# Second attention: maxima products in pairs of row groups, scores over all 128 rows, layout copies at other slots

**Profile.** One profiled execution on the slowest core, in us unless ns is written; L12 is line 12 of the kernel. 1 busy time (PEld: TensorE's weight loads), 2 busy tenths in 40 slices (PEclk: granted clock), 3 DMA queues, 4 the chain that ended last, 5 costly groups with the idle time before them and its releaser, 6 DMA issues. The chain is left out here.

```text
span 2412.8 us, 46061 instructions; the slowest of 8 cores (2395.6 to 2412.8 us)
## 1 busy us (share of the span) xinstructions
PE 2109.1 (87%) x15663; PEld 1307.1 (54%) x15663; DVE 1611.1 (67%) x3990; ACT 1358.4 (56%) x3013; POOL 1147.8 (48%) x1039
## 2 busy tenths in 40 slices
PE   7799999358999999999999999999386996899993
PEld 3677777145555555555555555555145554455542
DVE  4688888356778777787877778785234662678842
ACT  2688888112666666666666666666122552366661
POOL 3112120001999999889999999999202003000000
PEclk9899999556999999999999999999675996699995
DMA  5222221202112112021211212010303000122101
GB/s 173 39 50 51 42 49 29 40 18 56 40 27 67 40 54 53 18 75 26 71 37 54 53 41 67 17 54 13 100 6 69 1 1 16 23 28 32 26 19 27
DMA packets 101009, 102.61 MB, mean 43 GB/s; under 512 B 71287, under 2 KB 89496, under 8 KB 97768
## 3 DMA queue, kind: packets, MB, share of 16 engines
q1 hardware_dynamic: 100776, 99.67, 18.3%
HBM read 44.37 MB, written 26.63 MB: 29 GB/s over the span
## 5 line engine op out<-in xcount | busy, mean ns | idle before, releaser
L1574 DVE TENSOR_REDUCE a_part_max<-a_psM 128x1 f32<-128x448 f32 (+1 forms) x1600 | 983.8, 673 | 302.4 <-PE a_psM L1440 301.9
L1547 ACT ACTIVATE a_prob<-a_psS 128x448 f32<-128x448 f32 (+1 forms) x1800 | 821.4, 540 | 363.5 <-PE a_psS L1454 358.5
L1440 PE MATMUL a_psM<-a_KS,a_QS 96*128 96x448 f32 (+1 forms) x1792 | 660.8, 391 | 25.5 <-DVE a_part_max L1574 13.3
L1454 PE MATMUL a_psS<-a_QS,a_KS 97*128 97x448 f32 (+1 forms) x1800 | 672.8, 391 | 10.2 <-DMA a_QS<-a_neg 3.8
L1348 POOL TENSOR_TENSOR a_sums<-a_sums,a_prob 128x448 f32<-128x448 f32 x448 | 522.1, 1165 | 64.2
L1348 POOL TENSOR_TENSOR a_sums<-a_prob 128x448 f32<-128x448 f32 x448 | 510.3, 1158 | 33.5 <-ACT a_prob L1547 33.5
L1454 PEld LDWEIGHTS a_psS<-a_QS,a_KS 97*128 97x128 f32 x1800 | 337.8, 190 | 267.2 <-ACT a_prob L1547 142.9
L1440 PEld LDWEIGHTS a_psM<-a_KS,a_QS 96*128 96x128 f32 (+1 forms) x1792 | 335.0, 191 | 118.0 <-DVE a_part_max L1574 75.5
L1469 PE MATMUL a_psO<-a_prob,a_V 128*32 128x448 f32 (+1 forms) x3456 | 397.7, 542 | 0.0
L525 ACT ACTIVATE na_S<-na_S,na_low 112x280 f32<-112x280 f32 x448 | 223.3, 523 | 40.2 <-DVE na_low L557 37.9
L459 PE MATMUL na_psT<-ident,na_S 112*100 112x112 f32 (+1 forms) x1344 | 201.2, 262 | 15.2 <-ACT na_probT L513 12.5
(11 more groups left out here) (290 smaller groups left out, 1898.0 us busy)
## 6 DMA issues: line engine op xcount, KB each, us to landing
scratch_a_part<-a_O SPq DMA_DIRECT2D x56, 224.0 KB
a_sides<-scratch_a_part SPq DMA_DIRECT2D x8, 1568.0 KB, 7.4
scratch_na_qk<-room SPq DMA_DIRECT2D x14, 448.0 KB, 2.9
na_QS<-scratch_na_qk SPq DMA_DIRECT2D x64, 98.0 KB
na_KS<-scratch_na_qk SPq DMA_DIRECT2D x64, 98.0 KB
a_KS<-a_k_hi SPq DMA_DIRECT2D x16, 392.0 KB
a_QS<-a_q_hi SPq DMA_DIRECT2D x16, 392.0 KB
scratch_a_den<-a_D SPq DMA_DIRECT2D x224, 1.8 KB
```

Of the source, the lines that this page charges most:

```text
L1440: mm = pe.matmul(psM[0:QC, bank + i, 0:KB], QS[u % qk.bufs][SPLIT_ROWS, QC * c:QC * (c + 1)], KS[u % qk.bufs][SPLIT_ROWS, KB * kb:KB * (kb ...
L1454: pe.matmul(psS[:, n % RING, 0:TB], KS[u % qk.bufs][r, P * c:P * (c + 1)], QS[u % qk.bufs][r, TB * s:TB * (s + 1)], start=True, stop=True) ...
L1547: act.activation(prob[:, n % PROBS, :], psS[:, n % RING, 0:TB], ACT.Exp, scale=scale).then_inc(exp_done, 1)
L1574: dve.tensor_reduce(part_max[0:QC, seg[0] % 2, at:at + len(pairs)], psM[0:QC, bank:bank + len(pairs), 0:KB], AX.X, ALU.max).then_inc(item_ ...
```

**Starting point.**

| what | value |
|---|---|
| time, median of 2 runs | 2463.02 us (2424.82 and 2501.22) |
| time of the profiled execution | 2414.63 us |
| its span, slowest core (all cores) | 2412.8 us (2395.6 to 2412.8) |
| granted TensorE clock, all cores | 0.902 to 0.913 of full speed |
| PE, DVE, ACT, POOL busy over the span | 87%, 67%, 56%, 48% |
| first and last maxima product of the second attention | about 2064 and 2326 us |

**Reference program.**

```python
qkv = (x @ qkv_w.T).reshape(B, N, 3, H, D).transpose(2, 0, 3, 1, 4)   # H = 8, D = C // H = 8
q, k, v = (qkv[0], qkv[1], qkv[2])
attn = jnp.einsum('bhnd,bhmd->bhnm', q, k) * scale
attn = jax.nn.softmax(attn, axis=-1)
out = jnp.einsum('bhnm,bhmd->bhnd', attn, v)
```

**Patch.** Only for heads of 8 channels: the three parts stand on rows 0 to 23 instead of 0, 32 and 64, and a second copy of them on rows 32 to 55. The two products of one item of maxima read the first and the second copy in turn, so they lie in different row groups of the array. The queries of the maxima have tiles of their own (`QM`); those of the scores (`QS`) have the parts on rows 0 to 23, the maxima on row 24 and zeros up to row 127, and the scores contract all 128 rows. A head takes 15 layout copies instead of 6 (6 of keys, 6 and 3 of queries). They are issued in three parts of five at the slots 19, 28 and 44 of a head instead of all at slot 4; those of head 1 come before the first row load. The clears of the operands change with the layout.

```diff
-SPLIT_ROWS, MAX_ROW = slice(0, 96), 96
+class Operand:
+    def __init__(self, first, between, parts, hd):
+        self.first, self.between, self.parts = first, between, parts
+        self.products = slice(first, first + between * (parts - 1) + hd)
+        self.shifted = slice(first, first + between * parts + 1)
+        self.shift = first + between * parts
...
+        self.for_scores = Operand(0, hd, 3, hd)
+        self.for_maxima = [self.for_scores] if hd == COL else [self.for_scores, Operand(COL, hd, 3, hd)]
+        top = self.for_scores.shift + 1 if hd == COL else P
+        self.score_rows = slice(0, top)
+        self.QS = [sb(f"QS{i}", [top, self.QW], F32R) for i in range(self.bufs)]
+        self.KS = [sb(f"KS{i}", [top, NPAD], F32R) for i in range(self.bufs)]
+        self.QM = self.QS if hd == COL else [sb(f"QM{i}", [2 * COL, self.QW], F32R) for i in range(self.bufs)]
+        self.layout_count = 6 if hd == COL else 15
...
-        for r, part in zip((0, 32, 64), (self.hi, self.lo, self.hi) if x else (self.hi, self.hi, self.lo)):
-            yield dst[r:r + self.hd, 0:n].bitcast(F32), part[x][at, :].bitcast(F32)
+        held = [((self.KS if x else self.QM)[i], operand) for operand in self.for_maxima]
+        if self.QM is not self.QS and not x:
+            held.append((self.QS[i], self.for_scores))
+        for dst, operand in held:
+            for k, part in enumerate((self.hi, self.lo, self.hi) if x else (self.hi, self.hi, self.lo)):
+                r = operand.first + operand.between * k
+                yield dst[r:r + self.hd, 0:n].bitcast(F32), part[x][at, :].bitcast(F32)
...
-            clears = [(x[0:MAX_ROW, :].bitcast(F32), 0.0) for x in qk.QS]
-            clears += [(x[0:MAX_ROW + 1, :].bitcast(F32), 0.0) for x in qk.KS]
-        clears += [(x[MAX_ROW:MAX_ROW + 1, 0:N].bitcast(F32), 1.0) for x in qk.KS]
+            clears = [(x[:, N:NPAD].bitcast(F32), 0.0) for x in qk.KS]
+            clears += [(x[:, 0:N].bitcast(F32), 1.0) for x in qk.KS]
+            clears += [(x[:].bitcast(F32), 0.0) for x in qk.QS]
...
-        for k, after in enumerate((40, 65, 90) if APART else (4, 4, 4)):
-            layout_at = max(NCH * steps * (u - qk.bufs + 1), 0) + after
+        for k, after in enumerate((40, 65, 90) if APART else (19, 28, 44)):
+            first_at = NCH * steps * (u - qk.bufs + 1)
+            layout_at = first_at + after if first_at >= 0 else -1
...
-                for dst, part_of in [*qk.layouts(u, 1), *qk.layouts(u, 0)][2 * k:2 * k + 2]:
+                per = qk.layout_count // 3
+                for dst, part_of in [*qk.layouts(u, 1), *qk.layouts(u, 0)][per * k:per * (k + 1)]:
...
-                    mm = pe.matmul(psM[0:QC, bank + i, 0:KB], QS[u % qk.bufs][SPLIT_ROWS, QC * c:QC * (c + 1)], KS[u % qk.bufs][SPLIT_ROWS, KB * kb:KB * (kb + 1)],
+                    r = qk.for_maxima[i % len(qk.for_maxima)].products
+                    mm = pe.matmul(psM[0:QC, bank + i, 0:KB], qk.QM[u % qk.bufs][r, QC * c:QC * (c + 1)], KS[u % qk.bufs][r, KB * kb:KB * (kb + 1)],
...
-                r = slice(0, MAX_ROW + 1)
+                r = qk.score_rows
```

More of the change, by code:

```diff
@@ L1021, in __init__ @@
         self.bufs = 2 if hd == COL else 3
-        self.QS = [sb(f"QS{i}", [MAX_ROW + 1, self.QW], F32R) for i in range(self.bufs)]
-        self.KS = [sb(f"KS{i}", [MAX_ROW + 1, NPAD], F32R) for i in range(self.bufs)]
+        self.for_scores = Operand(0, hd, 3, hd)
[6 more added lines that the diff above has]
+        self.layout_count = 6 if hd == COL else 15
         self.of = (queries, keys)
@@ L1049, in layouts @@
         at = slice(self.hd * (u % self.per), self.hd * (u % self.per + 1))
-        dst, n = (self.KS if x else self.QS)[u % self.bufs], self.N if x else self.NQ
-        for r, part in zip((0, 32, 64), (self.hi, self.lo, self.hi) if x else (self.hi, self.hi, self.lo)):
-            yield dst[r:r + self.hd, 0:n].bitcast(F32), part[x][at, :].bitcast(F32)
-LAYOUTS = 6
+        i, n = u % self.bufs, self.N if x else self.NQ
+        held = [((self.KS if x else self.QM)[i], operand) for operand in self.for_maxima]
[5 more added lines that the diff above has]
+                yield dst[r:r + self.hd, 0:n].bitcast(F32), part[x][at, :].bitcast(F32)
 def prepare_attention(nc, core, name, hd, wq, wk, wv, taug, V, qk):
@@ L1077, in prepare_attention @@
         NJ = len(qk.blocks)
-        if hd == 32:
-            clears = [(x[0:MAX_ROW, qk.NQ:qk.QW].bitcast(F32), 0.0) for x in qk.QS]
-            clears += [(x[0:MAX_ROW + 1, N:NPAD].bitcast(F32), 0.0) for x in qk.KS]
-        else:
-            clears = [(x[0:MAX_ROW, :].bitcast(F32), 0.0) for x in qk.QS]
-            clears += [(x[0:MAX_ROW + 1, :].bitcast(F32), 0.0) for x in qk.KS]
-        clears += [(x[MAX_ROW:MAX_ROW + 1, 0:N].bitcast(F32), 1.0) for x in qk.KS]
+        if hd == COL:
+            shift = qk.for_scores.shift
+            clears = [(x[0:shift, qk.NQ:qk.QW].bitcast(F32), 0.0) for x in qk.QS]
+            clears += [(x[qk.score_rows, N:NPAD].bitcast(F32), 0.0) for x in qk.KS]
+            clears += [(x[shift:shift + 1, 0:N].bitcast(F32), 1.0) for x in qk.KS]
+        else:
+            clears = [(x[:, N:NPAD].bitcast(F32), 0.0) for x in qk.KS]
+            clears += [(x[:, 0:N].bitcast(F32), 1.0) for x in qk.KS]
+            clears += [(x[:].bitcast(F32), 0.0) for x in qk.QS]
         @block.sync
@@ L1097, in _ @@
                     sp.dma_start(dst, part).then_inc(laid_out, 16)
-            sp.wait_ge(laid_out, 16 * LAYOUTS)
+            sp.wait_ge(laid_out, 16 * qk.layout_count)
         @block.gpsimd
@@ L1322, in wait_layout @@
             if u >= 1:
-                eng.wait_ge(laid_out[u % qk.bufs], 16 * LAYOUTS * len(range(u % qk.bufs or qk.bufs, u + 1, qk.bufs)))
+                eng.wait_ge(laid_out[u % qk.bufs], 16 * qk.layout_count * len(range(u % qk.bufs or qk.bufs, u + 1, qk.bufs)))
         @block.gpsimd
@@ L1355, in load_row @@
                 for c in range(first, end):
-                    sp.dma_start(QS[u % qk.bufs][MAX_ROW:MAX_ROW + 1, QC * c:QC * (c + 1)].bitcast(F32),
+                    sp.dma_start(QS[u % qk.bufs][shift:shift + 1, QC * c:QC * (c + 1)].bitcast(F32),
                                  neg[0:QC, k % 2, c - first:c - first + 1].bitcast(F32)).then_inc(row_loaded[k % 2], 16)
```

**Effect.** New time over old: 1.0109, so slower.

The changed kernel takes 2444.40 us (median of 11 runs), the kernel before 2420.42 us (median of 10): a ratio of 1.0109, 95% interval 1.0086 to 1.0133, so 1.1% or 26 us slower. Forecast were 2413 us and a small gain. The profiled execution took 2443.65 us.

The account below looks back on a forecast made before the run. VectorE's maxima reduces and TensorE were taken to limit the second attention in turn. The terms -18 - 7 + 11 + 2 = -12 us, taken from 2425 us, gave 2413 us, range 2385 to 2460.

Parts of the forecast that it names:

- the full clock of the stretch: Second attention: TensorE was taken as 96 to 98% busy at full clock from 2160 to 2320 us.
- strongest way to the other side: Row loads come late behind 15 copies, or less busy TensorE gets a lower clock: stage 40 us longer than counted, 2453 us.
- slower by over 2%: Outcome for the whole kernel's time, given chance 0.07; within 2% had 0.86, faster by over 2% 0.07.
- a pair should save 0.19 us: Maxima products side by side in two row groups: 30 us of TensorE over 157 reduces, 18 us counted as gained.
- -18 - 7 + 11 + 2 us: Pairing gains 18 us, fewer clears 7; issuing more copies costs 11, head 1's copies before the first row load 2.
- The fewer long clears: Preparation before the layouts: long memsets fall from five to three, so about 7 us come free.
- The 15 copies: Before the first product: issuing 15 copies instead of 6 takes 18 us instead of 7.1, 11 more.
- Head 1's copies ahead of the first row load: Copies for head 1 stand before the first row load and cost another 2 us.
- the copy queue falls behind: With 15 instead of 6 copies a head, row loads come late; 5 us a head, stage 40 us longer, 2453 us.
- The scores over 128 rows: Scores in the second attention stream the same 392 columns over 128 rows: no change in time.

**Why the prediction was wrong.**

**The main cause: the clock.** A small gain was forecast (2413 us), and the kernel became slower. With the paired products of 24 rows TensorE stays longer at 1.2 GHz. Before, the granted clock rose within some 4 us of the first score and held, but for one fall of 3.4 us on one core; after, it rose 12 to 32 us behind the first score and fell back later (core 3 spent 61 us at 1.2 GHz in all, the mean of the cores 32 us instead of 4), with the engine busy the whole time. There two slots take 1.59 us instead of 0.94. The stretch of the maxima grew from a mean of 261.6 us to 278.8, on the slowest core to 290.8, and the kernel from 2420.42 to 2444.40 us (ratio 1.0109). With 30 extra full-array products put ahead of the first score, and nothing changed behind it, the part behind it fell from 257.4 to 243.3 us, against 240.6 before: 14.2 of the 16.8 us lost are the clock's. With the pairs undone, one product after the other over 128 rows, and all else of the change kept, the kernel took 0.9997 of the time before.

What in the pairs lowers the clock is less sure. With zeros added so that each product of a pair reads 64 rows instead of 24, the ratio went from 1.0109 to 1.0036, though the loads ran ahead no better; that speaks for the rows. But no load runs ahead around products of 24 rows (below), while loads do around those of 128. No run has narrow products with their loads ahead, so what share this lost overlap has in the low clock is open.

**The step that failed first** was to carry the full clock of the stretch (1.00 from 2160 to 2320 us) over to other products. The prediction named a lower granted clock, beside late copies, as its strongest way to the other side, with 2453 us, but gave it no term in the sum, and the chance of slower by over 2% was 7%. The measured 2444.4 us lie nearer to that than to 2413, and inside the range of 2385 to 2460. It reasoned from TensorE being "less busy"; that is not what happened. The engine was busy 10.00 of 10 us while the clock was at 0.50, with 24 of 128 rows filled in each maxima product. The Trainium skill, in "TensorE: Matmul & The Clock Gate", "What's actually happening", says that the clock has a half and a full level and that the gate follows how busy the engine has recently been. The traces agree that there are two levels, but they do not agree with that rule taken as the busy share of the profile: with the maxima products one after the other over 128 rows the engine is 98% busy at a granted clock of 1.00, and with the same products over 24 rows it is 100% busy at 0.50 to 0.71. The measurement decides.

**The step that failed second**: "a pair should save 0.19 us", 18 us in all. This was the largest term of the sum, and it came to nothing. With the 30 extra products ahead of the first score, the part behind it took 241.3 us on the two cores whose clock never fell, and with pairs of 64 rows and the same extra products 241.2 to 241.5 us on five of six such cores, against 240.6 before. The pair itself is shorter in the record (0.46 instead of 0.57 us), but records of neighbouring products overlap, and their length was the wrong measure. From start to start, a pair holds the engine 0.38 to 0.39 us and two single products hold it 0.40; and the two scores behind a pair take 0.55 to 0.56 us instead of 0.46. So two slots take 0.94 us with a pair and 0.86 us without. The time shows little of this, since single products too wait for VectorE's reduces of 1.08 us a few slots on, and then take 1.00 us and more. The weight loads of the changed kernel, core 3, show where the 0.19 us went:

```profile
2219.65 0.17 PEld L1462 LDWEIGHTS a_psM<-a_KS,a_QM 24*112 24x112 f32 x2 [0.26 <-issue]
2220.03 0.34 PEld L1476 LDWEIGHTS a_psS<-a_QS,a_KS 128*128 128x128 f32 x2 [0.22 <-issue]
2220.59 0.17 PEld L1462 LDWEIGHTS a_psM<-a_KS,a_QM 24*112 24x112 f32 x2 [0.21 <-issue]
```

Each load starts with its own product (2220.03 and 2220.04; 2220.59 and 2220.59), and the load engine stands 0.21 to 0.26 us before it for nothing that the profile names. In the one-after-the-other kernel the load of the next score starts 0.2 us ahead. So the loads that used to hide under the running product stand in the open wherever the kernel changes between row groups and the whole array, which is twice in every two slots; that eats the pair's gain. Summed over 2120 to 2330 us, the loads of the scores had 20.7 us of such standing before them in the kernel before:

```profile
L1454 PEld LDWEIGHTS a_psS<-a_QS,a_KS 97*128 97x128 f32 x317 | 57.6, 188 | 40.4 <-issue 20.7 <-ACT a_prob L1547 7.8 <-DMA a_QS<-a_neg 3.7
```

In the same 210 us of the kernel with pairs of 64 rows and extra products it was 46.7 us (core 5). The Trainium skill, in "TensorE: Matmul & The Clock Gate", "The mechanism", says that a load is pulled ahead when it goes to another row group or to the background buffer. The trace agrees for the one-after-the-other kernel, whose loads for the same rows run 0.2 us ahead; in the changed kernel no load runs ahead where the tile shape changes. That the shape change and nothing else stops it was read from the rows; no run isolates it.

**The sum, redone.** Of -18 - 7 + 11 + 2 us the first term came to about nothing and the other three to +2 (1.7 up to the first maxima product, 0.4 from there to the first score). The rest of the 24 us between the medians is the clock, which had no term: 14 us on the mean of the cores, and by the estimate from its two periods 23 on the slowest, core 3 (61 us at the lower level instead of 4).

**The copies: right.** The fewer long clears were to free 7 us: they take 11.4 us (2032.24 to 2043.61) instead of 19.1. The 15 copies were to take 18 us to issue, 11 more: they took 17.4, 10.3 more. From the first weight copy to the first maxima product it came to 31.3 us (2032.24 to 2063.58) instead of 29.7 (2034.21 to 2063.89), so +1.7 us where -7 and +11 make +4. Head 1's copies ahead of the first row load were to cost 2 us: the first score waits 3.7 us for its row instead of 0.8, but the maxima products ahead of it run sooner, and the first score is only 0.4 us later. The new slots alone, put into the kernel before, gave a ratio of 0.9981. That the copy queue falls behind did not happen: with all 15 copies and the maxima products one after the other the time is that of before.

**The scores over 128 rows: right**, no cost: 239.5 us behind the first score with them, 240.6 without.

**What to carry to other kernels.**

Before packing small products side by side, look at what stands around them: if full-array products come between, compare the time from start to start with the next instruction, not the length of the record, since the loads that came free of charge may stop doing so. A full granted clock belongs to the products that were measured; a change that gives them fewer rows needs a clock term of its own in the sum, and the cheap test is to run the same operands with rows of zeros added, which was free here for single products (ratio 0.9997). When cores of one kernel suddenly differ by 18 us where they agreed within 2, read the granted clock of each before looking for a wait.

**What was not expected of the hardware.**

The size of it. Two kernels with the same copies, the same order and as many products, all one after the other, differ in whether a maxima product reads 24 rows or 128 with 104 of them zero on the query side; the first took 2600.53 us and the second 2420.58. TensorE was busy 40.00 of 40 us in the first, at a granted clock of 0.50 in one stretch and 0.71 in the next. By the estimate from the two periods, some 128 of the 170 us are the clock's, and the rest is there at full clock too (1.13 instead of 0.86 us for two slots). And the clock can be helped from outside: 30 extra products ahead of the first score, 392 columns each, took the part behind it from 257.4 to 243.3 us, though they cost 5.1 us themselves, as TensorE was still at 1.2 GHz when it ran them.
